# One attention pipeline, five small edits: a weight load moved to the start, two weight splits, a row-scaling order, a transpose's wait and a transpose's place

## The chip, the cores and the metric

The kernel runs on one core of one Trainium2 chip. The time is device microseconds for one execution, the median of several runs.

## What is computed

One transformer layer over 32 batches of 256 tokens, width 512: cross-attention with 16 heads of 32, then a mixture of eight experts, of which each token takes two.

```python
x = x + xattn(layernorm(x), ctx, ctx, mask, wq, bq, wk, bk, wv, bv, wo, bo)
x = x + ffn(layernorm(x), w_gate, c_fc, c_proj)

def xattn(q, k, v, mask, ...):          # 16 heads, d_k = 32
    qh, kh, vh = proj(q, wq, bq), proj(k, wk, bk), proj(v, wv, bv)
    scores = where(mask, qh @ kh.T / sqrt(32), -1e9)
    out = softmax(scores) @ vh
    return out @ wo.T + bo

def ffn(x, w_gate, c_fc, c_proj):       # 8 experts, top 2, capacity 2048
    scores = softmax(x @ w_gate); weights, idx = top_k(scores, 2)
    ...                                 # each token to its two experts
    h = silu(a) * g;  out = sum(weight * (h @ c_proj))
```

The inputs and outputs are float32. Each float32 product with weights is made as three passes of a high part and a low part (`w_hi`, `w_lo`; `xt_hi`, `xt_lo` and so on), which ScalarE (high, a rounded copy) and VectorE (low, the difference) prepare.

## The kernel before

Two blocks run one after the other: `attention_block`, which handles attention, the second layer norm and the routing for all batches, and `expert_block`, which nothing in this change touches.

`attention_block` is a software pipeline that is written out by hand. Every engine runs its own `step(n)` for n from -2 to 34, and batch b passes through four steps: its keys and queries are projected in step b-1 (`proj`), its attention is computed in step b (`heads`), its output projection and second layer norm in step b+1 (`tail`), its gate and routing in step b+2 (`late`), with its records stored in step b+3. Each engine takes its instructions strictly in the order in which they are written, and the engines wait for each other by semaphores. So an instruction that waits holds up all that is behind it on its engine.

A batch has four chunks of four heads; chunk g is numbered g = 4n to 4n+3. For one chunk:

- TensorE makes the scores (`score(g)`, L969), all of chunk g once the masking of chunk g-1 is done (`masked`).
- VectorE adds the mask and takes the row minimum (`mask_scores`, L652, two instructions a head, semaphore `masked`).
- ScalarE makes the exponents and the row sums (`exponents`, L483).
- VectorE inverts the row sums (`invert`, L661, semaphore `inverted`).
- GpSimd scales the rows (`scale`, L384, two instructions a head, semaphore `normed`).
- For an even chunk VectorE transposes 32x32 blocks (`turn`, L671) and the SP queue moves them across partitions into `probs_m` (`move`, L270). For an odd chunk TensorE transposes them (`probs_turn(g, r)`, L907, one head at a time) into the banks of the scores, and ScalarE copies them out (`turned_out`, L466). `probs_turn(g, r)` also waits until head r of the next chunk has been masked, because it overwrites that head's scores.
- TensorE multiplies by the values (`attend`, L952).

Two places of a step matter here. At the end of step n, VectorE masks chunk 4n+3, takes the moments of `x2` of batch n-1 (`moments_x2`, L590 and L594), prepares `at_lo` (L630), inverts heads 2 and 3 of chunk 4n+3, and then normalises `x2` (`normalise_x2`, L599), for which it needs the reciprocal root from GpSimd (`root(1, n-1)`, L348 and L351). Only behind that, in step n+1, does it mask chunk 4(n+1). GpSimd has in this place the scales of chunk 4n+3 and the root.

In the middle of step n, TensorE projects the keys of batch n+1 (`keys`, L917: m = 0, 1 into `bank_b`, m = 2, 3 into `bank_c`) and transposes the first half of the normalised x (`x_turn(n+1, 0)`, L874) into `bank_a`. `bank_a` is shared: in the same step `gate_sum(n-2)` (L1037) has put the logits of batch n-2 there, and VectorE copies them out in `logits_out(n-2)` (L693), which it has behind the masking of chunk 4n+1. `x_turn(b, 0)` waits for `logits_copied` to reach b-2, that is for batch b-3.

The four attention weights are loaded raw in the order k, q, v, o (`load_w(0)` to `load_w(3)`) into buffers that are free at the time (`w_raw`), and split into `w_hi` (`weights_hi`, L424) and `w_lo` (`split_w`, L623). The fourth shares its buffer with the first, so it is loaded when the first has been split.

Of the kernel before, what the change touches and what calls it, by code (L numbers as in the profile page):

```python
# [26 lines left out]
BATCH, SEQ, D = 32, 256, 512  # L27
# [3 lines left out]
HPC = P // DK  # L31
# [23 lines left out]
def need(eng, sem, value):  # L55

    if isinstance(value, int) and value <= 0:
        return
    eng.wait_ge(sem, value)
# [12 lines left out]
def attention_block(nc, x, ctx_t, mask, w_attn, b_qk, b_v, b_o, w_gate, out, xn2_rows, table):  # L72
# [4 lines left out]
    with ExitStack() as stack:  # L77
# [6 lines left out]
        def sem(name):  # L84
# [50 lines left out]
        x2t = x2.rearrange("p t (c i) -> p (t c) i", i=SEQ)  # L135

        w_raw = [a.rearrange("p a t (c i) -> p (a t c) i", i=i).rearrange("p (c j) i -> p c (j i)", j=D // i)
                 for a, i in ((x2_xn2, D), (probs[:, 0:4], SEQ), (v, D), (x2_xn2, D))]
        stats = sb("stats", [P, 2, TILES, 6])
        moments = sb("moments", [P, 2, TILES, 2])  # L140
        shifted = sb("shifted", [P, 2, TILES])
# [30 lines left out]
        w_split = sem("w_split")  # L172
# [65 lines left out]
        def has(n):  # L238

            return 0 <= n < BATCH  # L240
# [14 lines left out]
        with nc.Block() as block:  # L255

            @block.sync
            def _(sp):
                def load_w(i):
                    sp.dma_start(w_raw[i], w_attn[W_ORDER[i]]).then_inc(w_loaded[i], 16)  # L260

                def move(g):


                    need(sp, attended, g - 1)
                    for a in range(GROUPS):
                        settle(sp)
                        sp.wait_ge(turned, g // 2 * GROUPS + a + 1)
                        for j in range(GROUPS):
                            sp.dma_start(probs_m[a * DK:(a + 1) * DK, j, :],  # L270
                                         blocks[j * DK:(j + 1) * DK, a, :]).then_inc(moved, 16)

                load_x(sp, 0)
                load_c(sp, 0)
                load_w(0)
                sp.wait_ge(wg_cleared, 1)
                sp.dma_start(wg[:, :, 0:EXPERTS], w_gate).then_inc(setup_loaded, 16)
                sp.dma_start(bias_qk[:, :, :], b_qk).then_inc(setup_loaded, 16)
                sp.dma_start(bias_v[:, :], b_v).then_inc(setup_loaded, 16)
                sp.dma_start(bias_o[:, :], b_o).then_inc(setup_loaded, 16)  # L280
                sp.dma_start(mask_u8[:, :, :], mask.rearrange("(t p) k -> p t k", p=P)).then_inc(setup_loaded, 16)
                load_w(1)
                load_w(2)

                sp.wait_ge(pool_const, 8)
                for e in range(EXPERTS):
                    sp.dma_start(table[e * CAPACITY:(e + 1) * CAPACITY, :].rearrange(
                        "(p s) r -> p s r", p=P), default_rec[:, :, :]).then_inc(defaults_stored, 16)
                sp.dma_start(out[TOKENS:TOKENS + P, :], zeros).then_inc(defaults_stored, 16)
                sp.dma_start(xn2_rows[TOKENS:TOKENS + P, :], zeros).then_inc(defaults_stored, 16)  # L290

                sp.wait_ge(w_split, 1)
                load_w(3)
                for g in range(0, BATCH * DC, 2):
                    move(g)
                sp.wait_ge(defaults_stored, 16 * (EXPERTS + 2))
                sp.wait_ge(x2_stored, 16 * BATCH)
                sp.wait_ge(xn2_stored, 16 * BATCH)

            @block.gpsimd  # L300
            def _(pool):
# [86 lines left out]
                def step(n):  # L388
                    if n == -2:
                        root(0, 0, ln1_var, ln1_chain, ln1_rstd, xn_ready)  # L390
                    for c in range(DC):
                        g = n * HEADS + c * HPC
                        if c == 1 and has(n - 3):
                            if n == 3:
                                pool.wait_ge(defaults_stored, 16 * (EXPERTS + 2))
                            for i in range(TILES * TOP_K):
                                records(n - 3, i)
                        if c == 2 and has(n + 2):
                            for i in range(DC):
                                split_c(n + 2, i)  # L400
                        if c == 3 and has(n):
                            add_bias(n)
                        if has(n):
                            for r in range(2 if c == 3 else 3):
                                scale(g + r)
                        if c == 0 and has(n + 1) and n >= 0:
                            root(0, n + 1, ln1_var, ln1_chain, ln1_rstd, xn_ready)
                        if c == 3 and has(n - 1):
                            root(1, n - 1, ln2_var, ln2_chain, ln2_rstd, xn2_ready)
                        if has(n):  # L410
                            for r in range(2 if c == 3 else 3, HPC):
                                scale(g + r)

                for n in STEPS:
                    step(n)
# [3 lines left out]
            def _(act):  # L419
# [68 lines left out]
                def step(n):  # L488
# [32 lines left out]
                    if heads:  # L521
                        v_out(n, 0)
                        v_out(n, 1)

                    if late:
                        act.wait_ge(gate_full, n - 1)
# [12 lines left out]
                    if proj:  # L539
                        qk_out(1, n + 1, 0, bank_b)  # L540
                        qk_out(1, n + 1, 1, bank_c)
                    if n == -1:
                        weights_hi(2)

                    if n == 0:
                        weights_hi(3)
                    for r in range(HPC):
                        if heads:
                            exponents(h + 2 * HPC + r)
# [20 lines left out]
                    if proj:  # L570
                        qk_out(0, n + 1, 0, bank_b)
                        qk_out(0, n + 1, 1, bank_c)
                    if has(n + 2) and n >= -1:
                        load_x(act, n + 2)
                    if has(n + 3):
# [6 lines left out]
            def _(dve):  # L582
# [188 lines left out]
                def step(n):  # L771
# [39 lines left out]
                        invert(g * HPC + 3)  # L811
                    if proj and n >= 0:
                        normalise_x(n + 1)

                    if heads:
                        for a in range(GROUPS):
# [42 lines left out]
                        invert(g * HPC + 3 * HPC + 3)  # L859
                    if tail:  # L860
                        normalise_x2(n - 1)
                    if n in (-1, 0):
                        split_w(n + 3)

                for n in STEPS:
                    step(n)
# [2 lines left out]
            def _(pe):  # L869
# [28 lines left out]

                def probs_turn(g, r):

                    pe.wait_ge(normed, g * HPC + r + 1)
                    if g + 1 < BATCH * DC:

                        pe.wait_ge(masked, (g + 1) * HPC + r + 1)
                    for u in range(TILES):
                        for t in range(TILES):
                            last = nc.tensor.transpose(scores_ps[r][:, u, t * P:(t + 1) * P],  # L907
                                                       probs[:, (g * HPC + r) % RING, t, u * P:(u + 1) * P],
                                                       ident[:, :])
                    last.then_inc(pe_turned, 1)  # L910
# [145 lines left out]
                def step(n):  # L1056
# [38 lines left out]
                    if proj:  # L1095
                        keys(n + 1, 0)
                        keys(n + 1, 1)
                        keys(n + 1, 2)
                        if n >= 0:
                            x_turn(n + 1, 0)  # L1100
                        keys(n + 1, 3)

                    if heads:
# [389 lines left out]
```

## Time and profile before

| what | value |
|---|---|
| median of 3 runs | 2903.83 us (2903.31 to 2904.62) |
| the profiled execution, its own time | 2904.62 us |
| its span | 2902.8 us |
| mean granted TensorE clock over the span | 0.986 of full |
| TensorE busy over the span | 2795.4 us (96%) |
| VectorE, ScalarE, GpSimd busy | 1560.2, 1400.3, 1270.3 us |

Times within the span are microseconds from its start. The attention part lies ahead of about 1280 us, the experts behind 1318 us. A row of the timeline gives start, duration, engine, line of the kernel, operation, output tile, input tiles, shapes and count, and in brackets how long the engine was idle ahead of it and who released it. PE is TensorE's matmuls, DVE VectorE, ACT ScalarE, POOL GpSimd. Ends of matmuls are modelled: in an unbroken stream each begins 0.12 to 0.16 us ahead of the end shown for the one before it. `x_xn` is the name the profile gives to `x2` and `xn2`, which are halves of one buffer.

### The profile page before, as it was taken

The page shows a single profiled execution, that of the slowest core. Times are in us where ns is not written, and L with a number is a line of the kernel's source. Part 1 is how long each engine was busy: PE and PEld are TensorE (multiplying, and loading weights), DVE is VectorE, ACT ScalarE, POOL GpSimd, SP SyncE. Part 2 cuts the span into 40 slices and gives each one's busy share as a digit, 9 for nine tenths or more (in the row PEclk, how much of TensorE's full clock was granted, in tenths as well). Part 3 has the DMA queues.
Part 4 walks back from the last instruction along what each step waited for, and adds up shares of the span by engine and source line. Part 5 has one row for each costly group of instructions (what it writes and reads, how often), then busy time and mean ns, then how long its engine had stood idle before and what let it go on. Part 6 is the DMA issues. An engine that isn't in the chain of part 4 may idle for free.

```text
span 2902.8 us, 53377 instructions
## 1 busy us (share of the span) xinstructions
PE 2795.4 (96%) x17696; PEld 2295.8 (79%) x17696; DVE 1560.2 (54%) x5034; ACT 1400.3 (48%) x3686; POOL 1270.3 (44%) x1917
## 2 busy tenths in 40 slices
PE   6999999999999999938999999999999999999998
PEld 5888888888888888726888888888888888888886
DVE  5788888888888888834333242332332332423331
ACT  5777777777777777723233232232332322323321
POOL 5677777777777777641122222222121212121211
PEclk9999999999999999968999999999999999999999
DMA  4343344444334344335343443434343434343312
GB/s 149 96 112 112 110 118 111 115 112 118 109 100 113 111 112 118 93 95 133 90 91 91 84 99 81 101 81 95 87 95 78 105 77 95 85 86 93 74 30 29
DMA packets 217032, 281.64 MB, mean 97 GB/s; under 512 B 38720, under 2 KB 128832, under 8 KB 215232
## 3 DMA queue, kind: packets, MB, share of 16 engines
q1 hardware_dynamic: 153696, 144.89, 19.2%
q0 software_dynamic: 32768, 67.26, 12.8%
q10 hardware_dynamic: 30304, 66.07, 6.7%
q8 instruction: 153, 2.51, 0.4%
q14 instruction: 111, 0.91, 0.1%
HBM read 109.53 MB, written 67.90 MB: 61 GB/s over the span
## 4 chain that ended last, share of the span: by engine, by line
PE 54%; DMA 1%; SPq 0%; issue 0%; POOL 0%; DVE 0%; ACT 0%; POOLq 0%
PE a_ps L1427 18%; PE g_ps L1427 18%; PE y_ps L1442 18%; DMA out<-y,recs 0%; SPq L1220 0%; DMA xg<-xn_rows,gather_ids 0%; POOL xg L1266 0%; DMA lists<-table 0%; DMA x_quarters<-xg 0%; DVE xe_lo L1361 0%; POOL out L1294 0%; ACT xe_hi L1321 0%; DVE x_turned L1374 0%; ACT y L1354 0%; DVE act_part L1374 0%
## 5 line engine op out<-in xcount | busy, mean ns | idle before, releaser
L1294 POOL DMA_INDIRECT out<-y,recs x128 | 205.7, 1607 | 1186.5 <-ACT y L1354 840.5
L384 POOL TENSOR_SCALAR probs<-probs,row_inv 128x256 f32<-128x256 f32 x1024 | 502.2, 507 | 267.2 <-DVE row_inv L661 261.2
L483 ACT ACTIVATE probs<-probs,low 128x256 f32<-128x256 f32 x1024 | 511.0, 502 | 188.2 <-DVE low L652 165.8
L1401 DVE TENSOR_TENSOR hidden<-act_part,g_ps 128x512 f32<-128x512 f32 x192 | 132.1, 688 | 858.9 <-ACT act_part L1340 858.9
L652 DVE CUSTOM_DVE_ANT_0 probs<-scores_ps,mask_add,row_any 128x256 f32<-128x256 f32 x1024 | 429.0, 474 | 28.8 <-PE scores_ps L969 28.8
L1427 PE MATMUL a_ps<-xe_hi,fc_hi 128*128 128x512 f32 x768 | 300.2, 391 | 39.8 <-DVE xe_lo L1361 39.8
L1427 PE MATMUL a_ps<-xe_lo,fc_hi 128*128 128x512 f32 x768 | 299.8, 390 | 0.0
L1427 PE MATMUL a_ps<-xe_hi,fc_lo 128*128 128x512 f32 x768 | 299.7, 390 | 0.0
L1427 PE MATMUL g_ps<-xe_hi,fc_hi 128*128 128x512 f32 x768 | 299.0, 389 | 0.0
L1427 PE MATMUL g_ps<-xe_lo,fc_hi 128*128 128x512 f32 x768 | 298.8, 389 | 0.0
L1442 PE MATMUL y_ps<-pj_hi,ht_lo 128*128 128x512 f32 x768 | 298.8, 389 | 0.0
L1442 PE MATMUL y_ps<-pj_hi,ht_hi 128*128 128x512 f32 x768 | 298.8, 389 | 0.0
L1442 PE MATMUL y_ps<-pj_lo,ht_hi 128*128 128x512 f32 x768 | 298.8, 389 | 0.0
L1427 PE MATMUL g_ps<-xe_hi,fc_lo 128*128 128x512 f32 x768 | 298.8, 389 | 0.0
L1340 ACT ACTIVATE act_part<-a_ps 128x512 f32<-128x512 f32 x192 | 114.8, 598 | 357.2 <-PE g_ps L1427 357.1
L1354 ACT ACTIVATE y<-y_ps,recs 128x512 f32<-128x512 f32 x128 | 88.3, 690 | 353.2 <-PE y_ps L1442 322.7
L1361 DVE TENSOR_TENSOR ht_lo<-hidden,ht_hi 128x512 fp32r<-128x512 f32 x192 | 133.1, 693 | 132.4 <-ACT ht_hi L1345 132.4
L1321 ACT CAST xe_hi<-x_turned 128x512 fp32r<-128x512 f32 x125 | 77.6, 621 | 255.8 <-DVE x_turned L1374 255.8
L1427 PEld LDWEIGHTS a_ps<-xe_hi,fc_hi 128*128 128x128 f32 x768 | 144.7, 188 | 71.2 <-DVE xe_lo L1361 39.9
L483 ACT ACTIVATION_READ_ACCUMULATOR probs<-probs,low 128x1 f32 x1024 | 193.8, 189 | 0.0
L1345 ACT CAST ht_hi<-hidden 128x512 fp32r<-128x512 f32 x192 | 119.3, 621 | 145.5 <-DVE hidden L1401 145.5
L671 DVE STREAM_TRANSPOSE blocks<-probs 128x512 f32<-128x512 f32 x256 | 159.4, 680 | 31.0 <-POOL probs L384 31.0
(172 smaller groups left out, 6510.3 us busy)
## 6 DMA issues: line engine op xcount, KB each, us to landing
probs_m<-blocks SPq DMA_DIRECT2D x1024, 64.0 KB
x_quarters<-xg SPq DMA_DIRECT2D x512, 64.0 KB, 2.0
fc_raw<-in_c_fc SPq DMA_DIRECT2D x24, 1024.0 KB, 5.7
out<-x_xn ACTq DMA_DIRECT2D x32, 512.0 KB, 2.8
xn_rows<-x_xn ACTq DMA_DIRECT2D x32, 512.0 KB, 4.9
cin<-in_ctx_t ACTq DMA_DIRECT2D x31, 512.0 KB, 5.8
xin<-in_x ACTq DMA_DIRECT2D x31, 512.0 KB, 4.3
pj_raw<-in_c_proj SPq DMA_DIRECT2D x8, 1536.0 KB, 6.6
```

The source lines that it names most:

```text
L384: last = nc.gpsimd.tensor_scalar(probs[:, r, t, :], probs[:, r, t, :], row_inv[:, r, t:t + 1], 1.0, ALU.mult, ALU.mult)
L483: last = nc.scalar.activation(probs[:, r, t, :], probs[:, r, t, :], ACT.Exp, scale=-1.0, bias=low[:, r, t:t + 1], accum_out=row_sum[:, r, ...
L652: last = nc.vector.tensor_tensor_reduce(out=probs[:, r, t, :], in0=scores_ps[g % HPC][:, t, :], in1=mask_add[:, t, :], scale=row_any[:, t: ...
L671: nc.vector.transpose(blocks[:, a, :].rearrange("p (b l) -> p b l", l=DK), of[:, :, a, :]).then_inc(turned, 1)
L1294: nc.gpsimd.indirect_dma_start(out=out[:, :], out_offset=bass.IndirectOffsetOnAxis(ap=recs[:, i * CT + t, 0:1].bitcast(U32), axis=0), in_= ...
L1340: nc.scalar.activation(act_part[:, m % 2, :], a_ps[m % 2][:, :], ACT.Silu).then_inc(silu_done, 1)
L1345: nc.scalar.copy(ht[0][:, m, :], hidden[:, m % 2, :]).then_inc(ht_hi_done, 1)
L1354: nc.scalar.activation(y[:, t, :], y_ps[t % 2][:, :], ACT.Copy, scale=recs[:, i * CT + t, 1:2].bitcast(F32)).then_inc(y_ready, 1)
L1361: nc.vector.tensor_tensor(dst, source, hi.bitcast(F32), ALU.subtract).then_inc(done, 1)
L1401: nc.vector.tensor_tensor(hidden[:, m % 2, :], act_part[:, m % 2, :], g_ps[m % 2][:, :], ALU.mult).then_inc(gated, 1)
L1427: last = nc.tensor.matmul(bank[:, :], fc[a][:, c * 2 + half, m * P:(m + 1) * P], xt[b][:, i % 2, c, :], start=first, stop=(c == DC - 1 and ...
L1442: last = nc.tensor.matmul(y_ps[t % 2][:, :], ht[a][:, m, t * P:(t + 1) * P], pj[b][:, m, :], start=first, stop=(m == MC - 1 and (a, b) == ...
```

## The change

- `w_raw[3]` (the output weights) is `probs_m` in place of the `x2_xn2` buffer. Its load is issued with the others at the start, and SP no longer waits for `w_split` 1 ahead of it. The first `move` waits for `w_split` 4.
- `weights_hi(2)` on ScalarE goes from behind the key copies (`qk_out(1, ...)`) to behind the query copies (`qk_out(0, ...)`) of step -1. `split_w(2)` stays at the end of VectorE's step -1.
- `weights_hi(3)` goes from behind the key copies of step 0 to behind `v_out` of step 0; `split_w(3)` goes from the end of VectorE's step 0 to ahead of `turn(0, ...)`.
- On GpSimd, in the last quarter of a step, three scales come ahead of `root(1, n-1)` and one behind it, in place of two and two.
- `probs_turn` waits once, at r = 0, for all four heads of its chunk to be scaled, in place of once a head.
- `x_turn(n+1, 0)` goes ahead of `keys(n+1, 2)`.

```diff
         w_raw = [a.rearrange("p a t (c i) -> p (a t c) i", i=i).rearrange("p (c j) i -> p c (j i)", j=D // i)
-                 for a, i in ((x2_xn2, D), (probs[:, 0:4], SEQ), (v, D), (x2_xn2, D))]
+                 for a, i in ((x2_xn2, D), (probs[:, 0:4], SEQ), (v, D))] + [probs_m[:, :, :]]
...
                     need(sp, attended, g - 1)
+                    if g == 0:
+
+                        sp.wait_ge(w_split, 4)
...
-                load_w(1)
-                load_w(2)
+                for i in range(1, 4):
+                    load_w(i)
...
-                sp.wait_ge(w_split, 1)
-                load_w(3)
                 for g in range(0, BATCH * DC, 2):
                     move(g)
...
                         if has(n):
-                            for r in range(2 if c == 3 else 3):
+                            for r in range(3):
                                 scale(g + r)
                         if c == 0 and has(n + 1) and n >= 0:
                             root(0, n + 1, ln1_var, ln1_chain, ln1_rstd, xn_ready)
                         if c == 3 and has(n - 1):
                             root(1, n - 1, ln2_var, ln2_chain, ln2_rstd, xn2_ready)
                         if has(n):
-                            for r in range(2 if c == 3 else 3, HPC):
-                                scale(g + r)
+                            scale(g + 3)
...
                     if heads:
                         v_out(n, 0)
                         v_out(n, 1)
+                    if n == 0:
+                        weights_hi(3)
...
                         qk_out(1, n + 1, 0, bank_b)
                         qk_out(1, n + 1, 1, bank_c)
-                    if n == -1:
-                        weights_hi(2)
-
-                    if n == 0:
-                        weights_hi(3)
+
...
                         qk_out(0, n + 1, 0, bank_b)
                         qk_out(0, n + 1, 1, bank_c)
+                    if n == -1:
+                        weights_hi(2)
...
                     if proj and n >= 0:
                         normalise_x(n + 1)
+                    if n == 0:
+                        split_w(3)
...
-                    if n in (-1, 0):
-                        split_w(n + 3)
+                    if n == -1:
+                        split_w(2)
...
                 def probs_turn(g, r):
 
-                    pe.wait_ge(normed, g * HPC + r + 1)
+                    if r == 0:
+                        pe.wait_ge(normed, (g + 1) * HPC)
...
                         keys(n + 1, 0)
                         keys(n + 1, 1)
-                        keys(n + 1, 2)
                         if n >= 0:
                             x_turn(n + 1, 0)
+                        keys(n + 1, 2)
                         keys(n + 1, 3)
```

## Rows read from the trace of the kernel before

**Rows 1.** Stretches: start and end, length, busy PE, PEld, DVE, ACT, POOL busy, granted clock, DMA share, GB/s.

```profile
600.00:900.00 300.00, 297.41 (x2640) 242.11 (x2639) 253.00 (x1051) 225.74 (x723) 224.99 (x397) 1.00 0.40 111
55.00:62.00 7.00, 4.44 (x58) 2.70 (x59) 3.19 (x8) 4.98 (x16) 6.37 (x11) 1.00 0.02 5
1230.00:1234.00 4.00, 4.00 (x21) 2.87 (x22) 2.74 (x13) 2.23 (x9) 3.66 (x7) 0.50 0.43 101
```

**Rows 2.** Timeline of ScalarE in step 7, a copy behind TensorE's transpose.

```profile
322.82 0.59 ACT L466 COPY probs_t<-scores_ps 128x512 f32<-128x512 f32 x1
```

**Rows 3.** Timeline of GpSimd, last part of step 7: scales and the root.

```profile
324.96 0.94 POOL L384 TENSOR_SCALAR probs<-probs,row_inv 128x256 f32<-128x256 f32 x2 [0.26 <-DVE row_inv L661]
...
333.50 0.23 POOL L348 TENSOR_SCALAR shifted<-moments 128x2 f32<-128x2 f32 x1 [0.57 <-DVE moments L594]
333.82 0.72 POOL L351 TENSOR_TENSOR rstd<-shifted,half_pow 128x2 f32<-128x2 f32 x1
334.63 2.29 POOL L384 TENSOR_SCALAR probs<-probs,row_inv 128x256 f32<-128x256 f32 x4
```

**Rows 4.** Timeline of VectorE, end of step 7 and start of step 8.

```profile
325.94 2.49 DVE L671 STREAM_TRANSPOSE blocks<-probs 128x512 f32<-128x512 f32 x4 [0.55 <-POOL probs L384]
...
333.99 0.15 DVE L661 RECIPROCAL row_inv<-row_sum 128x2 f32<-128x2 f32 x1
...
334.57 1.09 DVE L599 TENSOR_SCALAR x_xn<-x_xn,moments,rstd 128x512 f32<-128x512 f32 x2 [0.21 <-POOL rstd L351]
...
335.99 0.47 DVE L652 CUSTOM_DVE_ANT_0 probs<-scores_ps,mask_add,row_any 128x256 f32<-128x256 f32 x1
```

**Rows 5.** Timeline of TensorE, start of step 8: last of `values`, then `probs_turn`.

```profile
336.16 0.40 PE L931 MATMUL bank_b<-w_hi,ct_lo 128*128 128x512 f32 x1
336.61 0.63 PE L907 MATMUL scores_ps<-ident,probs 128*128 128x128 f32 x4
```

**Rows 6.** Timeline of GpSimd, step 7: a pair and the other root; chunk 29's last pair.

```profile
303.35 0.94 POOL L384 TENSOR_SCALAR probs<-probs,row_inv 128x256 f32<-128x256 f32 x2 [1.14 <-DVE row_inv L661]
304.37 0.25 POOL L348 TENSOR_SCALAR shifted<-moments 128x2 f32<-128x2 f32 x1
...
305.69 1.28 POOL L384 TENSOR_SCALAR probs<-probs,row_inv 128x256 f32<-128x256 f32 x2 [0.28 <-DVE row_inv L661]
...
316.21 0.94 POOL L384 TENSOR_SCALAR probs<-probs,row_inv 128x256 f32<-128x256 f32 x2 [1.31 <-DVE row_inv L661]
```

**Rows 7.** Timeline of TensorE, middle of step 7: first of `keys(8, 2)`, then `x_turn(8, 0)`.

```profile
312.17 0.28 PE L917 MATMUL bank_c<-ct_hi,w_hi 128*128 128x256 f32 x1
...
313.58 0.60 PE L874 MATMUL bank_a<-ident,xn 128*128 128x128 f32 x4
```

**Rows 8.** Timeline of VectorE, middle of step 7: the copy of the logits.

```profile
312.76 0.15 DVE L693 COPY logits<-bank_a 128x16 f32<-128x16 f32 x1
```

**Rows 9.** Timeline of ScalarE, start of the kernel.

```profile
31.75 0.47 ACT L451 ACTIVATE qk<-bank_c,bias_qk 128x256 f32<-128x256 f32 x1 [2.01 <-PE bank_c L917]
...
38.62 0.59 ACT L459 COPY v<-bank_c 128x512 f32<-128x512 f32 x1 [0.19 <-PE bank_c L931]
...
50.91 1.91 ACT L424 ACTIVATE w_hi<-x_xn 128x2048 fp32r<-128x2048 f32 x1
```

**Rows 10.** Timeline of VectorE, start of the kernel.

```profile
28.73 2.29 DVE L623 SCALAR_TENSOR_TENSOR w_lo<-v,w_hi 128x2048 fp32r<-128x2048 f32 x1 [6.84 <-ACT w_hi L424]
32.97 0.48 DVE L652 CUSTOM_DVE_ANT_0 probs<-scores_ps,mask_add,row_any 128x256 f32<-128x256 f32 x1 [1.96 <-PE scores_ps L969]
...
41.74 2.49 DVE L671 STREAM_TRANSPOSE blocks<-probs 128x512 f32<-128x512 f32 x4 [0.38 <-POOL probs L384]
```

**Rows 11.** Timeline of TensorE: two waits at the start, one near the attention's end.

```profile
59.19 1.07 PE L952 MATMUL attn_ps<-probs_t,v 128*32 128x256 f32 x16 [2.54 <-ACT probs_t L466]
...
71.00 0.63 PE L907 MATMUL scores_ps<-ident,probs 128*128 128x128 f32 x4 [0.48 <-DVE low L652]
...
1229.96 2.09 PE L969 MATMUL scores_ps<-qk 32*128 32x256 f32 x16 [3.20 <-DVE low L652]
```

## The prediction

> **What bounds the kernel now.** I read the table of stretches first. In the middle of the attention part TensorE is busy for 297.41 us of 300 at the full granted clock, VectorE, the next, for 253 [rows 1]. So TensorE sets the pace there with 2.6 us of idle time in 300, about 0.3 us a step of 38.15 us (one step's `probs_turn` follows the last one's by that much). Only what makes TensorE wait, or takes one of its few waits away, moves the time; an operation that goes from one place to another on VectorE, ScalarE or GpSimd is free as long as nothing on TensorE waits for it. The expert part is untouched and follows the attention part rigidly.
>
> The timelines of one steady step (step 7; the others repeat it) then show which waits are tight. At the start of step 8 TensorE's last matmul of `values(8, 0, 0)` ends at 336.16 + 0.40 = 336.56, and head 0 of `probs_turn(31, 0)` starts at 336.61 [rows 5]. In an unbroken stream it would have started some 0.15 us ahead of that end, at 336.4. It waits for `masked`: head 0 of chunk 32 is masked at 335.99 + 0.47 = 336.46 [rows 4], and a release takes 0.15 us here. That chain goes back over VectorE's normalisation of `x2`, which started at 334.57 after 0.21 us of waiting for GpSimd's `rstd` [rows 4], which ended at 333.82 + 0.72 = 334.54 [rows 3]. So the end of the root and the start of TensorE's turn hang together with no slack at all: 2.07 us apart, all of it VectorE's own work. The chain begins at TensorE too: ScalarE's copy at 322.82 follows TensorE's turn of head 2 [rows 2], the exponents of head 3 follow the copy, then come inversion, scaling (324.96) [rows 3], `turn` (325.94) [rows 4], masking, moments, root. A delay in this chain is paid by TensorE each step, and as the next step's chain starts from TensorE again, nothing pays it back.
>
> **The change part by part.**
>
> *Scales and root on GpSimd, steps 1 to 31.* Now the root starts at 333.50, and the second pair of scales waits behind it [rows 3]. After the change, the pair of head 2 comes first. It can't start until head 2 is inverted: VectorE does that at 333.99 + 0.15 = 334.14 [rows 4]. With the release seen elsewhere (0.15) it starts at 334.30. One pair takes 0.94, to 335.24, and a root that follows a pair begins 0.08 behind it (303.35 + 0.94 = 304.29, then 304.37) [rows 6], at 335.32. From the start of the root to the end of `rstd` are 1.04 us [rows 3], so it ends at 336.36, not 334.54: 1.82 us later. Behind `rstd` on VectorE stand `normalise_x2` and, in strict order, the masking of chunk 4(n+1), for which TensorE's `probs_turn` waits, and behind that all of TensorE. Head 0 is masked at 338.28 and TensorE turns at 338.43. Cost 1.82 us a step. The masked wait exists in the turns of steps 2 to 31, so 30 times (the roots of steps 1 to 30), and TensorE's turn follows the masking by 0.15 us in each of them now: 30 x 1.82 = 54.6 us. Bounds: 1.66 if the release cost nothing, 2.23 if the pair took 1.35 instead of 0.94, as the first of the two behind the root does now (2.29 less 0.94) [rows 3, 6]. As VectorE's masking, ScalarE's exponents and GpSimd's later scales start from the same late point, they stand to TensorE as now and give nothing back.
>
> *One wait for all four heads.* The last scale of chunk 29 ends at 316.21 + 0.94 = 317.15 [rows 6], and its turn comes over 1 us later, behind scores, `x_turn(8, 1)` and six matmuls of the output projection: nothing there. In those of chunk 4n+3 the last pair ends at 334.63 + 2.29 = 336.92 now [rows 3], so this edit alone would cost about 0.45 us a step. With the new order the last pair starts 0.1 behind `rstd`, at 336.46, and takes 1.35: scaled at 337.81, released by 337.96, ahead of the 338.43 of the masked wait. Hidden by that wait; 0 added. If the masked wait were not there, it would cost 1.5.
>
> *`x_turn(n+1, 0)` ahead of `keys(n+1, 2)`.* TensorE would come to it at 312.17, where the first matmul of `keys(8, 2)` now stands, not at 313.58 [rows 7]. But `bank_a` must be free: it waits for `logits_copied`, and VectorE copies the logits at 312.76 + 0.15 = 312.91 [rows 8], released at 313.06. So TensorE waits 0.89 us where it doesn't now. Over the 29 steps that have both a batch n+1 and a batch n-2 (n = 2 to 30) the same sum gives 0.85 to 0.89, mean 0.87: 25.2 us. Queued behind it are the keys, the scores of chunk 4n+2 and all that follows, and VectorE waits for those scores, so nothing makes up for it. On the other side ScalarE can make `xt_hi` some 0.6 us earlier and with it head 3's exponents; no wait of TensorE's ends there, so I count nothing.
>
> *Weight splits at the start.* `weights_hi(2)` now stands behind the last query copy: that begins at 31.75 and there are two, 0.84 in all, so it ends at 34.4 (1.91 us long) [rows 9]. `split_w(2)` (2.29) then runs from 34.45 to 36.75, and VectorE's first masking, at 32.97 now, comes behind it, +3.8 us [rows 10]. TensorE's values of batch 0 wait for the same split, to 36.9, about 4 us of idle time, and then ScalarE's copies of them, at 38.62 now [rows 9], come at about 45.4. `weights_hi(3)` stands behind those, to 47.9; `split_w(3)` to 50.2; `turn(0)`, at 41.74 now [rows 10], is 8.5 us late. What comes back: the 1.91 us that ScalarE spends at 50.91 now [rows 9], ahead of exponents that TensorE waits for (its 2.54 us at 59.19) [rows 11]; and 0.5 us at 71.00, where TensorE waits for masking behind `split_w(3)` [rows 11]. Net 8.5 - 1.9 - 0.5 = 6, with half a us for slow matmuls behind the idle time: 6.5. Bounds: 3.8 (only the first split late) and 10 (two drops of the clock on the path, 2 us each, below). The load from the start costs nothing: the fourth weight is needed 30 us later. SP's first `move` waits for a split that comes ahead of `turn(0)` anyway.
>
> *The end of the attention part.* Step 31's root is 1.82 late, and x2 of batch 30, for which TensorE waits there already, with it; now the turn of chunk 127 must also be made behind all four scales, in front of it on TensorE. Together 3 us (bounds 1.8 and 4).
>
> Sum: 54.6 + 25.2 + 6.5 + 3 = 89.3. The profiled execution took 2904.62 us, 1.8 more than its span and 0.8 more than the median. 2904.6 + 89.3 = 2993.9, by the median 2993.
>
> **TensorE's clock.** The wait of 2.54 us that ends at 59.19 left the granted clock at 1.00 (2.4 GHz) between 55 and 62 us; behind the 3.20 us that end at 1229.96 it was 0.50 (1.2 GHz) for four microseconds, which is 2 us lost [rows 1, 11]. The new stall is 2.0 us with 0.9 us more at another place, so the sum takes the full clock. The Trainium skill, "TensorE: Matmul & The Clock Gate", section "A second HAM failure mode: psum-queue depth-cycling", says that a kernel whose TensorE idles briefly but often between groups can swing between the two clocks. The trace so far doesn't: steady steps have such short waits and a granted clock of 1.00. By that rule each turn would start slow, and the sum would be that of the third rival below.
>
> **The rivals.**
>
> 1. *The two steady costs overlap.* If TensorE's 0.87 us at `x_turn` let the chain over VectorE and GpSimd get ahead, only the larger would count: 2993 - 25 = 2968. For it: VectorE is idle for 47 of 300 us [rows 1]. Against: behind the scores of chunk 4n+2 VectorE waits for TensorE, so it is late with it. 8%.
> 2. *The root's delay is hidden.* Were head 2 inverted and scaled while GpSimd waits for the moments anyway (0.57 us) [rows 3], less than 1.82 would be left; if nothing, 2993 - 54 = 2939, though then the one wait for all four heads shows. Against: the inversion comes 0.5 us behind the moments. 5%.
> 3. *The clock falls in every step.* 2 us as at 1229.96 [rows 1], 30 times, 60 us: 3053. It decides if a stall comes near 3 us. 6%.
> 4. *Faster.* Taking `x_turn` early frees ScalarE 0.6 us before the exponents; if that reached the chain that ends in the turn, TensorE's 0.3 us of idle a step would go, 30 times, and with the 2.4 us at the start: 2904 - 12 = 2892. It needs the logits copied before 312.0 and the root not later than now; the rows have 312.91 and 1.82 us. 3%.
> 5. *No effect:* gains at the start and stalls cancel, 2904: 2%.
>
> **How the numbers follow.** The forecast has 76%, its own range 2984 to 3011: the low bounds 49.8 + 24.6 + 3.8 + 1.8 = 80 and the high ones 66.9 + 25.8 + 10 + 4 = 107. To leave out no more than two in ten I go down to the first rival, 2966, and up to 3012. A measurement of this kernel can tell about 0.2% (6 us) from no change. Faster 0.03, within 0.02, slower 0.95 (the forecast and rivals 1 to 3).
>
> **What the changed profile would show.** A step of 40.85 us, not 38.15. A wait of TensorE's at L907 on VectorE's `low` (L652) of about 1.9 us, some 30 times, with `rstd` ending 2.1 us ahead of the turn. A wait at L874 for VectorE (the logits of L693) of 0.7 to 0.9 us, 29 times. GpSimd: pair, pair, pair, root, pair. At the start, `w_lo<-v` at 34.5 and TensorE idle for 4 us ahead of the values; `turn(0)` near 50. Unchanged: expert part, counts, and steps 2 to 31 of equal length. I am wrong if the stalls at L907 are under 1 us, if the one at L874 is missing, or if the clock in the middle of the attention part is under 1.

## The result: 2997.36 us against 2903.85 us, and where the 92 us are

| | before | changed |
|---|---|---|
| median of 4 runs | 2903.85 us | 2997.36 us (2996.22 to 2998.14) |
| ratio | | 1.0323, 95% interval 1.0311 to 1.0336 |
| profiled execution, own time | 2904.62 us | 2996.49 us (span 2994.7 us) |

The change makes the kernel 3.2% slower. The forecast was 2993 us, the range 2966 to 3012. The two profiled executions are 91.9 us apart, and all of it arises ahead of the first matmul of the experts, which moved from 1317.88 to 1409.64.

The waits of TensorE come first. These are two answers of the same view for the changed kernel, the first for the whole span, the second for 300 to 1200 us (total, times, longest).

```profile
PE scores_ps L909 <- DVE low L651: 57.0, 30, 2.2
...
PE bank_a L875 <- issue: 19.4, 29, 0.7
```

```profile
PE scores_ps L909 <- DVE low L651: 41.5, 22, 1.9
PE bank_a L875 <- issue: 14.8, 22, 0.7
```

The kernel before had in that same stretch only this:

```profile
PE scores_ps L969 <- ACT qk L451: 5.9, 23, 0.6
PE scores_ps L907 <- DVE low L652: 0.4, 1, 0.4
```

Both forecast stalls are there, 30 and 29 times. A reader should note the second, which the profile puts down to "issue": the time fits the release of the logits, shown below, but the view doesn't name them. And one wait is gone that nobody had touched, that for the query copies (5.9 us in 900).

Here is the end of step 7 and the start of step 8 in the changed kernel, GpSimd first, to lay beside [rows 3]:

```profile
355.50 0.94 POOL L384 TENSOR_SCALAR probs<-probs,row_inv 128x256 f32<-128x256 f32 x2 [1.38 <-DVE row_inv L660]
356.52 0.23 POOL L348 TENSOR_SCALAR shifted<-moments 128x2 f32<-128x2 f32 x1
356.84 0.72 POOL L351 TENSOR_TENSOR rstd<-shifted,half_pow 128x2 f32<-128x2 f32 x1
357.65 1.37 POOL L384 TENSOR_SCALAR probs<-probs,row_inv 128x256 f32<-128x256 f32 x2
```

VectorE, to lay beside [rows 4]:

```profile
355.18 0.15 DVE L660 RECIPROCAL row_inv<-row_sum 128x2 f32<-128x2 f32 x1
...
357.60 1.09 DVE L598 TENSOR_SCALAR x_xn<-x_xn,moments,rstd 128x512 f32<-128x512 f32 x2 [2.04 <-POOL rstd L351]
...
359.01 0.47 DVE L651 CUSTOM_DVE_ANT_0 probs<-scores_ps,mask_add,row_any 128x256 f32<-128x256 f32 x1
```

TensorE in steps 8 and 7, to lay beside [rows 5]; the first row, of step 8, is of the same chain as the rows above:

```profile
359.63 0.96 PE L909 MATMUL scores_ps<-ident,probs 128*128 128x128 f32 x4 [1.89 <-DVE low L651]
```

```profile
318.99 0.63 PE L909 MATMUL scores_ps<-ident,probs 128*128 128x128 f32 x4 [1.89 <-DVE low L651]
```

The chain is the one that was worked out: head 2 inverted at 355.33, its pair of scales from 355.50, the root behind the pair, `rstd` at 357.56, VectorE idle for 2.04 us instead of 0.21, head 0 masked at 359.48, TensorE's turn 0.15 us later.

The middle of step 7, TensorE and VectorE, to lay beside [rows 7, 8]:

```profile
333.53 0.63 PE L875 MATMUL bank_a<-ident,xn 128*128 128x128 f32 x4 [0.66 <-issue]
333.91 0.36 PE L919 MATMUL bank_c<-ct_hi,w_hi 128*128 128x256 f32 x1
```

```profile
333.27 0.16 DVE L692 COPY logits<-bank_a 128x16 f32<-128x16 f32 x1
```

The transpose of x starts 0.10 us after the end of the logits' copy (333.43).

The start of the kernel, ScalarE and VectorE, to lay beside [rows 9, 10], and TensorE:

```profile
31.99 1.91 ACT L423 ACTIVATE w_hi<-v 128x2048 fp32r<-128x2048 f32 x1
...
44.92 0.59 ACT L458 COPY v<-bank_c 128x512 f32<-128x512 f32 x1 [2.54 <-PE bank_c L933]
45.40 1.92 ACT L423 ACTIVATE w_hi<-probs_m 128x2048 fp32r<-128x2048 f32 x1
```

```profile
33.93 2.29 DVE L622 SCALAR_TENSOR_TENSOR w_lo<-v,w_hi 128x2048 fp32r<-128x2048 f32 x1 [12.32 <-ACT w_hi L423]
36.13 0.48 DVE L651 CUSTOM_DVE_ANT_0 probs<-scores_ps,mask_add,row_any 128x256 f32<-128x256 f32 x1
...
47.35 2.29 DVE L622 SCALAR_TENSOR_TENSOR w_lo<-probs_m,w_hi 128x2048 fp32r<-128x2048 f32 x1 [2.83 <-ACT w_hi L423]
49.56 2.48 DVE L670 STREAM_TRANSPOSE blocks<-probs 128x512 f32<-128x512 f32 x4
```

```profile
36.27 0.79 PE L933 MATMUL bank_b<-w_hi,ct_hi 128*128 128x512 f32 x1 [3.98 <-DVE w_lo L622]
...
77.47 0.60 PE L909 MATMUL scores_ps<-ident,probs 128*128 128x128 f32 x4
```

TensorE's first turn of step 1 was at 71.00 [rows 11]; it is at 77.47: 6.5 us for the start. By step 31 the turn has gone from 1215.82 to 1302.51, 86.7 us; by the first expert matmul it is 91.8.

What was not in the forecast's sum is the clock. These are the five microseconds around the turns of steps 7 and 8 (columns as in [rows 1]):

```profile
318.00:323.00 5.00, 4.01 (x24) 3.50 (x25) 4.76 (x22) 4.10 (x14) 2.27 (x5) 1.00 0.92 272
359.00:364.00 5.00, 4.37 (x19) 3.89 (x20) 4.59 (x22) 3.15 (x10) 1.90 (x5) 0.66 0.62 211
```

After one stall of 1.89 us the granted clock stays at 1.00, after the next it is at half (1.2 GHz) for most of a stretch of five microseconds (mean 0.66), and that step lasts 42.2 us instead of 40.65. Five of the 29 distances from turn to turn are of this kind in the profiled execution, those behind the turns of steps 8, 13, 18, 23 and 29.

### The profile page after: what moved, and what is told of

Read it like the earlier page. It is cut to its first block, busy times and chain, and to the rows that moved or that the text cites. A ratio compares the mean times of both kernels' runs of the same rounds, so it can differ in the third digit from the quotient of the medians.

```text
span 2994.7 us, 53189 instructions
## 1 busy us (share of the span) xinstructions
PE 2812.1 (94%) x17696; PEld 2306.0 (77%) x17696; DVE 1552.5 (52%) x5034; ACT 1404.5 (47%) x3686; POOL 1270.4 (42%) x1917
## 4 chain that ended last, share of the span: by engine, by line
PE 52%; DMA 1%; SPq 0%; issue 0%; POOL 0%; DVE 0%; ACT 0%; POOLq 0%
PE a_ps L1429 18%; PE g_ps L1429 17%; PE y_ps L1444 17%; DMA out<-y,recs 0%; SPq L1222 0%; DMA xg<-xn_rows,gather_ids 0%; POOL xg L1268 0%; DMA lists<-table 0%; DMA x_quarters<-xg 0%; DVE xe_lo L1363 0%; POOL out L1296 0%; ACT xe_hi L1323 0%; DVE x_turned L1376 0%; ACT y L1356 0%; DVE act_part L1376 0%
## 5 line engine op out<-in xcount | busy, mean ns | idle before, releaser
L1429 PE MATMUL a_ps<-xe_hi,fc_hi 128*128 128x512 f32 x768 | 300.4, 391 | 40.6 <-DVE xe_lo L1363 40.5
L909 PE MATMUL scores_ps<-ident,probs 128*128 128x128 f32 x1024 | 158.2, 279 | 69.4 <-DVE low L651 57.0
L909 PEld LDWEIGHTS scores_ps<-ident,probs 128*128 128x128 f32 x1024 | 127.2, 144 | 108.3 <-POOL probs L384 82.8
```

What stands on the lines that cost most here:

```text
L1429: last = nc.tensor.matmul(bank[:, :], fc[a][:, c * 2 + half, m * P:(m + 1) * P], xt[b][:, i % 2, c, :], start=first, stop=(c == DC - 1 and ...
```

## The experiments

Twelve kernels ran, each beside the kernel before on the same chip. "Before" was 2904.82 us in the first group of four, 2903.84 in the second, 2905.56 in the third. "Step" is the usual distance from one step's turn of chunk 4n+3 to the next step's in the profile, "long" counts those of the 29 distances from step 2 to step 31 that are longer by over 1.2 us. In the kernels with the 1.9 us stall each of these has a stretch at the lower clock in it; the one of the run with `x_turn` alone has none.

| kernel | median us | ratio to before (95%) | step | long |
|---|---|---|---|---|
| before | | | 38.15 | 0 |
| changed | 2997.36 | 1.0323 (1.0311 to 1.0336) | 40.65 | 5 |
| changed, order back | 2941.89 | 1.0126 (1.0110 to 1.0143) | 39.15 | 0 |
| changed, `x_turn` back | 2987.83 | 1.0289 (1.0272 to 1.0306) | 40.0 | 11 |
| changed, weights back | 2991.07 | 1.0298 (1.0281 to 1.0315) | 40.6 | 6 |
| changed, waits back | 2997.34 | 1.0316 (1.0299 to 1.0333) | 40.6 | 7 |
| before, order only | 2983.99 | 1.0282 (1.0265 to 1.0299) | 40.0 | 11 |
| before, `x_turn` only | 2922.67 | 1.0063 (1.0046 to 1.0079) | 38.8 | 1 |
| before, one wait only | 2919.81 | 1.0055 (1.0038 to 1.0072) | 38.5 | 0 |
| before, `x_turn` and logits early | 2899.38 | 0.9982 (0.9972 to 0.9991) | 37.95 | 0 |
| before, order, `normalise_x2` later | 2923.96 | 1.0061 (1.0044 to 1.0078) | 38.7 | 0 |
| before, `weights_hi(2)` only | 2908.47 | 1.0011 (1.0002 to 1.0021) | 38.15 | 0 |
| changed, `weights_hi(2)` back | 2993.55 | 1.0305 (1.0288 to 1.0322) | 40.6 | 7 |
| before, `x_turn`, logits, `normalise_x2` | 2908.21 | 1.0009 (0.9999 to 1.0018) | 38.2 | 0 |

### One part undone in the changed kernel

**Order back.**

```diff
-                            for r in range(3):
+                            for r in range(2 if c == 3 else 3):
                                 scale(g + r)
...
-                            scale(g + 3)
+                            for r in range(2 if c == 3 else 3, HPC):
+                                scale(g + r)
```

> The changed kernel with GpSimd's order of before again: two scales, root, two scales. My account: TensorE's wait for masking at the turn (2.04 us a step, 0.19 before) goes, -1.85 x 30 = -55.5; the one wait for four heads, hidden by it, then shows with 0.45 x 30 = +13.5; the five steps that are 1.6 us longer than the others (a lower clock behind the long stall) go too, -8: 2947 us, steps of 39.3 us. The rival, that the root's delay is hidden and other edits cost the time: above 2990.

Measured: 2941.89 us, 55.5 less, no long step. The waits of TensorE from 300 to 1200 us:

```profile
PE bank_a L876 <- issue: 14.8, 23, 0.7
PE scores_ps L910 <- POOL probs L384: 9.3, 23, 0.4
```

The masked wait is gone and the one wait for four heads stands in its place, 0.40 us a step, as was said it would. The time is 5 us under the 2947 that were expected. In the profiled executions the two kernels are 52.9 us apart: the steps are 1.5 us shorter instead of 1.35, the five long ones are gone, and from step 31's turn to the experts the two take the same time (107.1 and 107.2 us). The order is the largest term, shown.

**`x_turn` back.**

```diff
-                        if n >= 0:
-                            x_turn(n + 1, 0)
                         keys(n + 1, 2)
+                        if n >= 0:
+                            x_turn(n + 1, 0)
                         keys(n + 1, 3)
```

> The changed kernel with x_turn(n+1, 0) behind keys(n+1, 2) again. My account: TensorE's wait for the logits goes, -0.85 x 29 = -24.6; its wait for ScalarE's query copies (0.2 us a step), which the changed kernel has lost, comes back, +6: 2979 us. The rival, that this stall and the one at the turn overlap: no change, 2997. A third, that the lost wait has another cause: 2973.

Measured: 2987.83 us, 9.5 less, not 18. The step is 40.0, 0.65 us shorter, which over 29 steps is the 18.9 us expected, and the wait for the query copies is back:

```profile
PE scores_ps L909 <- DVE low L651: 41.2, 22, 1.9
PE scores_ps L971 <- ACT qk L450: 4.9, 22, 0.5
```

But eleven steps are long instead of five, at 1.6 us each: 9.6 us of the gain go to the clock. So the two stalls don't overlap, and the difference of two medians isn't the cost of an edit where a clock fall can go with it.

**Weights back.** All of the edits to `w_raw`, `load_w`, `move`, `weights_hi` and `split_w` undone.

> The changed kernel with all weight loads and splits as before. My account: TensorE's first turn of step 1 is 6.5 us earlier and all behind it rigidly: 2991 us. Rival: the start's delay is taken up by later slack: 2997.

Measured: 2991.07 us, 6.3 less; the turn of step 1 is at 71.38, 6.1 earlier. Right.

**Waits back.**

```diff
-                    if r == 0:
-                        pe.wait_ge(normed, (g + 1) * HPC)
+                    pe.wait_ge(normed, g * HPC + r + 1)
```

> The changed kernel with probs_turn waiting for each head by itself. My account: hidden in the steady steps behind the masked wait; in step 31, where TensorE waits 1.69 us for GpSimd's scales, it gives 1.9 us back, and at most 2 more in the last turn, which waits for x2 anyway: 2995 us. Rival: 0.45 us a step, 2984.

Measured: 2997.34 us, the same. Nothing of 0.45 us a step, so the rival falls. In the time, the 2 us that were expected at the end can't be told apart from the scatter of long steps (7 in this profile, 5 in the other). In the trace they are there: the turn of chunk 125 follows that of chunk 123 by 18.9 us instead of 20.8, and the first matmul of the experts follows that same turn of chunk 123 by 105.0 instead of 107.1.

### One part alone in the kernel before

**Order only**, the reverse of the first diff.

> The kernel before with only GpSimd's order changed (three scales, root, one scale). My account: 1.82 x 30 = 54.6, 1.8 at the end of the attention part, and some steps with a lower clock behind the 2.0 us stall (up to 8): 2960 to 2969 us, 2964 most likely. The rival, that the delay is hidden: 2904.

Measured: 2983.99 us (2978.57 to 2990.25), 80 more, outside what was expected. The regular steps are 40.0 us, 1.83 more than before: the stall has the size that was forecast. Eleven steps are 41.6, which are 18 us. Two turns of this run, 82 us apart. The first (356.20) is followed by a long step, and the second row shows the full clock back behind it; the other turn (437.72, third row) isn't followed by one:

```profile
356.00:361.00 5.00, 4.81 (x21) 4.07 (x22) 4.14 (x20) 3.32 (x11) 1.87 (x4) 0.66 0.73 206
361.00:366.00 5.00, 5.00 (x47) 3.80 (x49) 3.05 (x16) 4.54 (x14) 2.93 (x6) 1.00 0.00 0
437.00:442.00 5.00, 4.28 (x26) 3.66 (x27) 4.52 (x20) 4.37 (x14) 1.99 (x5) 1.00 0.76 239
```

30 x 1.83 + 11 x 1.6 + 1.8 at the end = 74; the profiled execution's span is 74.0 more than that of before. The median of the runs is 5.4 us above that execution, the fastest of the four. The scatter goes with the clock: from the fastest to the slowest the mean granted clock over the span falls from 0.978 to 0.974, which is worth about 12 us of 2980, and the times differ by 11.7.

**`x_turn` only**, the reverse of the second diff.

> The kernel before with only x_turn moved. My account: 0.87 x 29 = 25.2 less the 0.2 us a step of the wait for the query copies: 2923 us. If the copies' wait stays: 2929. The rival, that the other wait hides it: 2904.

Measured: 2922.67 us. Right: 18.8 more, a step of 38.8, 0.6 us over that of before. The one long step isn't the clock's: the granted clock is 1.00 all through it (184.95 to 225.37), and TensorE waits there 1.3 us for a masking. TensorE's only wait from 300 to 1200 us in this run is the one at L874, 14.9 us in 23 times; that for the query copies is gone here too, so it is the place of `x_turn` that takes it away.

**One wait only**, the reverse of the fourth diff.

> The kernel before with only the one wait for four heads. My account: the fourth head of chunk 4n+3 is scaled at 336.92 in the row, released 337.07, against a turn at 336.61: 0.45 x 30 = 13.8, and up to 3 at the end of the attention part: 2919 us. Rival: the waits were never tight, 2904.

Measured: 2919.81 us, 16 more, which is the sum that was expected. Its parts are met less well: TensorE waits for GpSimd's scales 9.6 us in 24 times, 0.40 each, the step grows by 0.35 us instead of 0.45, and the end of the attention part by 4.2 us instead of 3. The profiled execution, the fastest of the four, is only 12.4 us above that of before. This edit is free in the changed kernel only because the masked wait covers it.

### Taking the causes away

**`x_turn` and the logits early.** If the wait for the logits is the whole cost of the early `x_turn`, copying them earlier must remove it.

```diff
-                    def scores(g):
+                    def scores(g, between=None):
...
+                            if r == 0 and between:
+                                between()
...
-                        scores(g + 1)
-                    if late:
+                        scores(g + 1, (lambda: logits_out(n - 2)) if late else None)
+                    if late and not heads:
                         logits_out(n - 2)
...
-                        keys(n + 1, 2)
                         if n >= 0:
                             x_turn(n + 1, 0)
+                        keys(n + 1, 2)
```

> The kernel before with x_turn moved and VectorE's logits_out taken forward, behind the masking of head 0 of chunk 4n+1 instead of behind that of head 3. If the cost of moving x_turn is the wait for the logits alone, the stall goes, and what stays is the early start of ScalarE and GpSimd that took the query copies' wait away: 0.2 to 0.35 us a step under the kernel before, 2894 to 2898 us. Rival, that x_turn costs by its place (bank or matmul order): 2923, as with x_turn alone.

Measured: 2899.38 us, 0.18% under the kernel before, and its interval lies below 1; of the expected 6 to 10 us 4.5 came. What is left of TensorE's waits from 300 to 1200 us, after which hardly any idle time remains there:

```profile
PE scores_ps L909 <- DVE low L652: 0.3, 1, 0.3
PE scores_ps L971 <- ACT qk L451: 0.3, 1, 0.3
```

So the stall was the logits', which the changed kernel's profile hadn't named.

**Order changed, `normalise_x2` later.** The masking of a step's first head is put ahead of the normalisation that waits for the root. Not shown are the new order on GpSimd and the `between` of `scores`, both as above.

```diff
-                        scores(g)
+                        scores(g, (lambda: normalise_x2(n - 2)) if late else None)
+                    elif late:
+                        normalise_x2(n - 2)
...
-                    if tail:
-                        normalise_x2(n - 1)
```

> The kernel before with GpSimd's order changed, and VectorE's normalise_x2 taken from ahead of the next step's masking to behind the masking of its first head. If the cost of the order is that the masking stands behind normalise_x2 on VectorE, TensorE's 2.0 us wait at the turn goes and only the transpose of x2 behind it waits, 0.6 to 0.8 us a step, too short for the clock to fall: 2922 to 2930 us, no steps of 41.6 us. Rival, that the late fourth scale or GpSimd's load costs the time: as with the order alone, 2984.

Measured: 2923.96 us. Right: the same order on GpSimd costs 18 us here instead of 80, and no step is long. TensorE waits 13.4 us in 24 times for `x_xn`, at the transpose of x2, none for masking. Most of the cost of the order (62 of 80 us) lies in what is queued behind `normalise_x2` on VectorE.

**The same for the logits kernel.** `x_turn`, logits and `normalise_x2` moved as in the two diffs above, GpSimd's order as before.

> The kernel before with x_turn moved, logits_out behind the first head's masking (as in the run of those two), and normalise_x2 behind the first head's masking of the next step, GpSimd's order as before. If TensorE's turn hangs on VectorE's masking by 0.19 us a step as the rows of before say, it goes: 0.19 x 30 = 5.7 us under the 2899.4 of the run without it, 2894 us. Rival, that no wait is there and 0.15 us belongs to the modelled end: 2899.

Measured: 2908.21 us, 14 more than expected, and by the ratios 8 us more than without the edit (steps of 38.2, not 37.95). A miss. VectorE and TensorE at the start of step 8:

```profile
335.54 0.48 DVE L652 CUSTOM_DVE_ANT_0 probs<-scores_ps,mask_add,row_any 128x256 f32<-128x256 f32 x1 [0.80 <-PE scores_ps L971]
...
336.35 0.77 DVE L599 TENSOR_SCALAR x_xn<-x_xn,moments,rstd 128x512 f32<-128x512 f32 x1
```

```profile
337.63 0.33 PE L876 MATMUL bank_a<-ident,x_xn 128*128 128x128 f32 x1 [0.27 <-DVE x_xn L599]
```

The first masking can't begin before TensorE has made its scores, so VectorE idles 0.80 us with the root long there, and the normalisation behind it comes too late for the next transpose. The hidden 0.2 us moved from one transpose to the other and grew.

### The start in two

**`weights_hi(2)` only.**

```diff
-                    if n == -1:
-                        weights_hi(2)
...
                         qk_out(0, n + 1, 1, bank_c)
+                    if n == -1:
+                        weights_hi(2)
```

> The kernel before with only weights_hi(2) moved behind the query copies. My account: VectorE's first masking goes from 32.97 to 36.1, TensorE idles 4 us ahead of the first values and starts them at the lower clock; the values' copies are late, but weights_hi(3) is not behind them: everything 3 to 5 us later, 2908 us. If the fall of the clock is on the path as well: 2910.

Measured: 2908.47 us, 2.9 more; the first turn of step 1 is at 75.11 instead of 71.00.

**`weights_hi(2)` back in the changed kernel**, the reverse of that.

> The changed kernel with weights_hi(2) behind the key copies again, the fourth weight still early. My account: nearly all of the start's 6.5 us hangs on this line, because the early fourth weight alone only trades 1.9 us later for 1.9 us earlier: 2991 us, as with all weights back. Rival, that the early split of the fourth weight costs half of it: 2994.

Measured: 2993.55 us, 3.8 less by the medians and 5 by the ratios. The profile is clearer than the time. TensorE's first turn of step 1 in this run:

```profile
70.99 0.38 PE L909 MATMUL scores_ps<-ident,probs 128*128 128x128 f32 x2
```

That is the 71.00 of the kernel before [rows 11]. So all 6.5 us at the start hang on the one line, 4.1 by itself and the rest because the fourth weight's split stands behind value copies that it has made late. That the whole time fell less than 6.5 goes with seven long steps in place of five.

## Why the prediction was right, and where it was not

**The order on GpSimd: right.** Forecast 1.82 us for each of 30 turns, 54.6. The plain step with this edit alone is 1.83 us longer: 55 us. Undoing it in the changed kernel gives 55.5 by the medians and 52.9 between the profiled executions: steps 1.5 us shorter, as the wait for four heads shows instead, which is 45, and 8 for the five long steps. At the end it gives nothing, though alone it cost 1.8 us there: the one wait for four heads covers it.

**One wait for four heads: right in the steps, incomplete at the end.** It is covered in the steady steps, and uncovered it costs 0.35 us a step where 0.45 was forecast. But the sum had it only in the very last turn. In step 31 there is no next chunk's projection to keep TensorE busy, and the turn of chunk 125 waits for all four scales too:

```profile
1323.30 0.44 PE L909 MATMUL scores_ps<-ident,probs 128*128 128x128 f32 x2 [1.69 <-POOL probs L384]
...
1342.86 0.90 PE L909 MATMUL scores_ps<-ident,probs 128*128 128x128 f32 x3 [10.26 <-POOL probs L384]
```

The first costs 1.9 us (TensorE was 86.7 us behind the kernel before at the wait ahead of it, 88.6 at this turn), the second and x2 3.2 us. "Together 3 us" measured 5.1. With the waits back 2.1 of it go.

**`x_turn` early: the stall right, the term mis-sized.** Forecast 0.87 us in 29 steps, with nothing given back: 25.2. The stall is 0.82 (0.66 shown, and 0.16 because a matmul in a stream starts ahead of the modelled end), but the step grows by 0.65 only (0.6 with this edit alone). The term measured 18.8 us. The step that failed is "no wait of TensorE's ends there, so I count nothing": TensorE's wait for the query copies, 0.2 to 0.3 us a step, ended all the same, so something was given back. That `x_turn`'s place removes it is shown: TensorE has the wait in the runs that have `x_turn` at its old place, and not in those that have it early, whatever the order of the scales. How it does so is read from the rows alone, and no run separates it. GpSimd, relieved sooner, has its scales of chunk 4n+2 out of VectorE's way, and VectorE's small operations ahead of the last inversion are quicker. Before:

```profile
321.92 2.79 POOL L384 TENSOR_SCALAR probs<-probs,row_inv 128x256 f32<-128x256 f32 x6
```

```profile
324.38 0.34 DVE L722 TENSOR_TENSOR member<-chosen 128x16 bf16<-128x16 f32 x1
```

Changed:

```profile
341.90 1.85 POOL L384 TENSOR_SCALAR probs<-probs,row_inv 128x256 f32<-128x256 f32 x4
344.43 0.94 POOL L384 TENSOR_SCALAR probs<-probs,row_inv 128x256 f32<-128x256 f32 x2 [0.68 <-DVE row_inv L660]
```

```profile
345.73 0.17 DVE L721 TENSOR_TENSOR member<-chosen 128x16 bf16<-128x16 f32 x1
```

The first `member` runs inside GpSimd's scaling (to 324.71), the second 0.36 us behind it (345.37), and takes half as long. In the kernel before 25 of the 32 `member` additions overlap a scaling (0.34 us each) and 7 don't (0.17); in the changed kernel none does.

**The start: the size right.** 6.5 forecast, 6.5 measured at the turn of step 1, 6.3 by the time of the run that undoes it. Its steps stand, half a microsecond early: `w_lo` at 33.93 (34.45), TensorE idle 3.98 (4), `turn(0)` at 49.56 (50.2). So the delay of `turn(0)` is 7.8 us instead of 8.5, and of it 1.3 come back instead of a net 2; the two differences cancel. And the values start at the lower clock: 0.79 us for the first matmul.

**The clock: wrong.** "So the sum takes the full clock", said the forecast, and the third rival took a fall in every step. Neither happened. It falls after 5 of 30 stalls of the same 1.89 us, at 1.6 us each, 8 us in the sum; with a step of 40.0 us, after 11. What the forecast lacked was a case between none and all. Two of the signs that it named came with it: steps 2 to 31 aren't equally long, and the mean granted clock from 300 to 1200 us is 0.99 instead of 1.00. "It decides if a stall comes near 3 us" was read out of two rows, one wait of 2.54 us without a fall and one of 3.20 with it, and it isn't so: 1.9 us is enough, at times. Nor is the first of the two rows a safe one. In the run with `x_turn` and the logits early the same wait, again 2.54 us long, is followed by the lower level:

```profile
58.48 1.57 PE L954 MATMUL attn_ps<-probs_t,v 128*32 128x256 f32 x16 [2.54 <-ACT probs_t L466]
```

```profile
58.00:63.00 5.00, 4.52 (x39) 2.72 (x40) 3.37 (x8) 1.27 (x3) 3.39 (x4) 0.66 0.16 39
```

The Trainium skill, "TensorE: Matmul & The Clock Gate", section "A second HAM failure mode: psum-queue depth-cycling", says of another kernel that short and frequent idle spells make the clock swing between its two levels. It does here, in part: after 5 of 30 stalls.

**The rivals.** That the two steady costs overlap is refuted by the run with `x_turn` back (steps 0.65 us shorter), that the root's delay is hidden by both runs on the order. The faster one had a condition, the logits copied earlier and the root not later; the kernel that meets it is the one at 2899.38 us, 4.5 under the kernel before where the rival had 12.

The sum again, as measured: 55 + 18.8 + 6.5 + 5.1 + 8 = 93.4, less 1.4 us net by which single steps were longer for other reasons in the kernel before (four, by 0.35 to 0.7 us) = 92.0, against 91.9 between the profiled executions. That the forecast's 89.3 came so near is in part luck: the misses, -6.4, +2.1 and +8 (less 1.4), partly cancelled each other.

What stays open: what decides after which of the equal stalls the clock falls. In the profiled executions it falls after 5 to 8 of the 30 stalls in the four kernels with a step of 40.6 us and after 11 in both with 40.0. In the changed kernel the falls come after the turns of steps 8, 13, 18, 23 and 29, with the waits back after 2, 7, 11, 16, 20, 25 and 29. A pattern as even as this, among stalls of one length, points to the moment at which a stall comes; no run moves the moment alone, so this isn't shown. With the steady stalls of 0.4 to 0.8 us in other kernels it never falls between steps 2 and 31.

## What to carry to other kernels

On an engine that takes its instructions in order, a wait costs what is queued behind it, not what it guards: the root was wanted by a normalisation nobody was in a hurry for, and the masking behind that was what TensorE waited for. Moving one head's masking ahead of it took the cost from 80 us to 18. The same move where the root wasn't late cost 8. When an instruction is moved forward, look up which shared buffer it needs and who still reads that: `x_turn` 1.4 us earlier is worth a little, but only once the copy of the logits goes ahead of it, which gave 2899.4 us, the best version here. And measure edits together and alone, with the steps counted in the profile: undoing `x_turn` gave 9.5 us by the time and 18.9 by the steps.

## What the runs showed of the hardware

- A stall of TensorE of 1.89 us in a stream at full clock is sometimes followed by the lower level: mean granted clock 0.66 over five microseconds, 1.6 us lost. With such a stall once per step of 40.0 us it came after 11 of 30 stalls, at 40.6 us after 5 to 8 of 30 in four kernels, and with stalls of 0.4 us or of 0.66 us once a step after none.
- VectorE's addition of two 128x16 tiles took 0.34 us while GpSimd was scaling rows (25 times in the kernel before) and 0.17 us while it wasn't (7 times there, 32 of 32 in the changed kernel). The Trainium skill, "GPSIMD Engine Reference", section "1. Specifications", says that GpSimd shares its SBUF interfaces with VectorE and contends with VectorE's instructions that have two SBUF inputs; the two durations agree with it.
- A pair of GpSimd's scales takes 0.94 us, but 1.37 us directly behind the root in the changed kernel, while VectorE normalises x2 (357.60 to 358.69).
